# Reading the last accumulators in two steps: first sums behind expert 62, third sums and gates sooner

## The chip, the cores and the metric

The kernel runs on one core of a Trainium2 chip. The metric is the time of one execution on the device, in microseconds: the median of several runs, lower is better. The profile is of one execution more; its span runs from the first to the last instruction in the trace, and the execution's own time is a little longer.

## What is computed

One transformer block on x of 8 batches x 512 tokens x 256 features (float32): a modulated layer norm, attention with 16 heads in a band of 64 tokens to either side, and then a mixture of 64 experts. Cut to what the change touches:

```python
h = layernorm(x) * (1 + cb) + sb                       # 4096 tokens, 256 features
topk_idx, topk_w = route(sigmoid(h @ gate_w.T))         # 8 of 64 experts for each token
buf[e, pos] = h[token]                                 # up to 256 rows for each expert
y = (silu(buf @ w_gate) * (buf @ w_up)) @ w_down       # for each expert: 256x256, 256x256, 128x256
ffn = zeros(n, 256).at[token].add(y_slots * w_slot)    # 8 addends for each token
x = x + gb * ffn                                       # gb: one row of 256 for each batch
```

## The kernel before

Five engines run programs of their own and wait for each other by semaphores. The batches' attention and routing come first (to about 620 us). There the rows that each expert gets are sent to a DRAM tensor `slots_d`, and x1 (the block's input plus the attention's output, divided so that one multiplication with the gates at the end gives the result) is stored as the start of an accumulator in DRAM.

Then the experts run in order, 0 to 63. For each: SP loads its 256 rows (`xg`, line 637), TensorE turns them and multiplies (lines 1382, 1394, 1404), ScalarE and VectorE make `hm`, ScalarE scales the output rows into `ys` (line 1018), and GpSimd adds them to a DRAM accumulator by two indirect DMAs with addition of 128 rows each (`scatter`, line 832; "halves" below). Each half costs GpSimd 1.54 us, which writes the DMA's descriptors. There are three accumulators `acc_d[0..2]`, so that the read-modify-write of one expert needs to wait only for the one before of the same accumulator (`rows_added(pool, same[-1])`). Experts 0 to 53 take them in turn; from 54 on only two are used, even experts `acc_d[0]` and odd ones `acc_d[1]`, so the third one (last added to by expert 53) is finished sooner:

```python
ACC = [e % 3 if e < 54 else e % 2 for e in range(E)]
```

The end adds the three and multiplies with the gates. For each of the 8 batches (512 tokens x 256 features, as a tile of 128 partitions x 1024):

- `f2[b]`: the batch's rows of `acc_d[2]`, the **third sums**. `load_f2` (line 628) loads them in four pieces of 128 KB, for batch b after expert 53 + b has landed.
- `fg`: the gate rows of all batches, one broadcast load of 1 MB (line 656).
- `fa[b][:, 0]` and `fa[b][:, 1]`: the rows of `acc_d[0]` and `acc_d[1]`, **first and second sums**, loaded by `load_f` (line 660) with 512 KB each, 4 KB per partition, after the six last experts have landed.
- VectorE waits for all third sums and gates, then does three operations for each batch, each waiting for the one before through the semaphore `fsum`: first + second (line 1861), + third (1863), x gates (1865).
- SP stores each batch when its gates are in (`store_f`, line 665), and waits at the very end for all stores.

What sets the order here is each engine's own program. SP issues its DMAs one after another in program order (hardware queue q1 in the profile), and a wait in front of one holds all that are behind it. GpSimd's indirect DMAs go by another queue (q0, "software_dynamic"). All queues are served by the same 16 DMA engines.

## Time and profile before

| | before |
|---|---|
| median of 3 runs | 906.13 us (905.16 to 908.19) |
| the profiled execution's own time | 907.57 us |
| its span | 905.8 us |
| mean granted TensorE clock | 0.894 |
| TensorE busy | 681.8 us (75%) |
| VectorE busy | 478.9 us (53%) |
| ScalarE busy | 394.4 us (44%) |
| GpSimd busy | 509.8 us (56%) |
| DMA | 191.47 MB, mean 211 GB/s |

The shares are means over stages that differ: in the attention TensorE is the busy one, in the experts' stage GpSimd, and in the last 33 us VectorE and the DMA engines alone have work. The change is in SP's and VectorE's programs of the last 80 us, so what counts is read there: from the chain of waits (which piece of work released which), the timelines of single engines, and the busy times by stretch.

### The profile page before, as it was taken

The page shows a single profiled execution, that of the slowest core. Times are in us where ns is not written, and L with a number is a line of the kernel's source. Part 1 is how long each engine was busy: PE and PEld are TensorE (multiplying, and loading weights), DVE is VectorE, ACT ScalarE, POOL GpSimd, SP SyncE. Part 2 cuts the span into 40 slices and gives each one's busy share as a digit, 9 for nine tenths or more (in the row PEclk, how much of TensorE's full clock was granted, in tenths as well). Part 3 has the DMA queues.
Part 4 walks back from the last instruction along what each step waited for, and adds up shares of the span by engine and source line. Part 5 has one row for each costly group of instructions (what it writes and reads, how often), then busy time and mean ns, then how long its engine had stood idle before and what let it go on. Part 6 is the DMA issues. An engine that isn't in the chain of part 4 may idle for free.

```text
span 905.8 us, 15461 instructions
## 1 busy us (share of the span) xinstructions
PE 681.8 (75%) x4760; PEld 466.9 (52%) x4787; DVE 478.9 (53%) x1964; ACT 394.4 (44%) x876; POOL 509.8 (56%) x519
## 2 busy tenths in 40 slices
PE   5679899999999999999797942006999888888000
PEld 3335556556566565565455522005888777676000
DVE  3065559869698697786787736201222222222048
ACT  2336566657566566665644511002444333334000
POOL 4000002057577476575767767772788888888810
PEclk9869999999999999999989975557999999999555
DMA  8684896748757577373536794107999998898997
GB/s 325 164 339 164 276 354 211 245 139 271 266 172 259 175 257 254 117 237 123 191 120 182 210 292 120 28 4 224 274 288 266 266 175 160 162 159 160 204 307 318
DMA packets 168334, 191.47 MB, mean 211 GB/s; under 512 B 22137, under 2 KB 150677, under 8 KB 168252
## 3 DMA queue, kind: packets, MB, share of 16 engines
q1 hardware_dynamic: 132220, 134.15, 46.6%
q0 software_dynamic: 30336, 38.03, 20.1%
q10 hardware_dynamic: 5696, 18.30, 5.3%
q8 instruction: 39, 0.64, 0.3%
q14 instruction: 43, 0.35, 0.1%
HBM read 100.64 MB, written 110.67 MB: 233 GB/s over the span
## 4 chain that ended last, share of the span: by engine, by line
PE 47%; POOL 14%; DMA 11%; DVE 10%; issue 9%; ACT 6%; ACTq 1%; SPq 1%; POOLq 0%; DVEq 0%
POOL acc_d L832 8%; PE outT L1171 7%; DMA acc_d<-ys,xg 7%; POOL slots_d L746 5%; PE scoresT L1394 5%; PE scoresT L1151 4%; PE stageA L1092 4%; PE scores L1129 4%; PE scoresT L1155 4%; PE stageA L1110 3%; PE stageC L1212 3%; ACT PT L890 2%; DMA Qs<-MT 2%; DVE junk L1453 2%; PE turns L1181 2%
## 5 line engine op out<-in xcount | busy, mean ns | idle before, releaser
L746 POOL DMA_INDIRECT slots_d<-H,dest x256 | 260.8, 1019 | 155.2 <-issue 87.9
L832 POOL DMA_INDIRECT acc_d<-ys,xg x124 | 191.6, 1545 | 55.0 <-issue 29.2
L1453 DVE CUSTOM_DVE_ANT_0 junk<-scores,mask 128x256 bf16<-128x256 f32 (+1 forms) x512 | 170.9, 387 | 72.1 <-PE scores L1129 70.8
L890 ACT ACTIVATE PT<-scoresT 128x512 f32<-128x512 f32 (+1 forms) x320 | 150.5, 509 | 47.5 <-PE scoresT L1155 45.6
L1394 PE MATMUL scoresT<-xgT,wgu 128*128 128x256 f32 x512 | 125.5, 388 | 17.5 <-ACT xgT L1005 17.4
L1151 PE MATMUL scoresT<-mask,identb 128*128 128x512 bf16 (+1 forms) x320 | 110.3, 345 | 18.7 <-ACT PT L890 14.5
L1394 PEld LDWEIGHTS scoresT<-xgT,wgu 128*128 128x128 f32 x512 | 95.4, 192 | 40.8 <-ACT xgT L1005 27.9
L1155 PE MATMUL scoresT<-Qs,Ks 98*128 98x256 bf16 (+1 forms) x640 | 110.9, 255 | 0.0
L1129 PE MATMUL scores<-Ks,Qs 96*128 96x256 bf16 (+1 forms) x512 | 93.7, 266 | 4.0 <-DVE mrowmax L1453 1.8
L1155 PEld LDWEIGHTS scoresT<-Qs,Ks 98*128 98x128 bf16 x640 | 64.0, 100 | 38.2 <-issue 8.6
L1171 PE MATMUL outT<-PT,Va 128*32 128x256 f32 (+1 forms) x1280 | 80.4, 356 | 1.8
L1842 DVE COPY xgT<-stageA 128x256 f32<-128x256 f32 x32 | 13.6, 425 | 118.2 <-PE stageA L1382 118.2
L874 ACT ACTIVATE parts<-stageA,bqk 128x512 bf16<-128x512 f32 x78 | 53.6, 687 | 42.3 <-PE stageA L1092 37.3
L1382 PE MATMUL scores<-ident,xg 128*128 128x128 f32 x128 | 24.9, 277 | 47.2 <-DMA xg<-slots_d 47.2
L1842 DVE COPY xgT<-stageC 128x256 f32<-128x256 f32 x32 | 13.6, 425 | 75.6 <-PE stageC L1382 75.6
L1151 PEld LDWEIGHTS scoresT<-mask,identb 128*128 128x128 bf16 x320 | 31.8, 99 | 39.8 <-ACT PT L890 22.2
L1005 ACT ACTIVATE xgT<-scores 128x256 f32<-128x256 f32 x64 | 24.7, 386 | 62.5 <-PE scores L1382 62.5
L1129 PEld LDWEIGHTS scores<-Ks,Qs 96*128 96x128 bf16 x512 | 44.4, 99 | 13.1 <-DVE mrowmax L1453 7.0
L1092 PE MATMUL stageA<-hT,wqkv 128*128 128x512 f32 x104 | 50.2, 605 | 0.0
L1171 PEld LDWEIGHTS outT<-PT,Va 128*32 128x32 f32 (+1 forms) x1280 | 28.9, 109 | 40.9 <-issue 25.2
L1018 ACT ACTIVATE ys<-outT,xg 128x256 f32<-128x256 f32 x64 | 26.9, 471 | 52.4 <-DMA acc_d<-ys,xg 45.3
L1018 ACT ACTIVATE ys<-turns,xg 128x256 f32<-128x256 f32 x64 | 26.9, 471 | 50.8 <-DMA acc_d<-ys,xg 43.1
(260 smaller groups left out, 1059.9 us busy)
## 6 DMA issues: line engine op xcount, KB each, us to landing
xg<-slots_d SPq DMA_DIRECT2D x64, 324.0 KB, 4.0
slots_d<-blank ACTq DMA_DIRECT2D x26, 648.0 KB, 5.2
parts_d<-parts SPq DMA_DIRECT2D x32, 384.0 KB, 3.4
Qs<-parts_d SPq DMA_DIRECT2D x96, 128.0 KB
Ks<-parts_d SPq DMA_DIRECT2D x90, 128.0 KB
acc_d<-zero SPq DMA_DIRECT2D x32, 272.0 KB
wgu<-L_ffn_w_gate_dram SPq DMA_DIRECT2D x64, 128.0 KB, 3.6
wgu<-L_ffn_w_up_dram SPq DMA_DIRECT2D x64, 128.0 KB, 3.7
```

The source lines that it names most:

```text
L746: pool.indirect_dma_start(out=slots_d[:, :], in_=H2[bt.par][:, t, :], in_offset=None, out_offset=bass.IndirectOffsetOnAxis(ap=dest[bt.par] ...
L832: pool.indirect_dma_start(out=acc_d[ACC[e]][:, :], in_=ys[e % NY][:, h, :], in_offset=None, out_offset=bass.IndirectOffsetOnAxis(ap=xg[e % ...
L874: sc_.activation(parts[:, j, k, :], bank[:, :], ACT.Identity, scale=SCALE if f < 2 else 1.0, bias=bqk[:, f:f + 1]).then_inc(sems["part"], 1)
L890: sc_.activation(PT[m % NPT][:, :, 0:w], src, ACT.Exp).then_inc(sems["exp"], 1)
L1018: sc_.activation(ys[e % NY][:, h, :], yb[:, h * D:(h + 1) * D], ACT.Copy, scale=xg[e % NX][:, h, D + e:D + e + 1]).then_inc(mo["yc"], 1)
L1092: last = mm(bank[:, :], wqkv[:, k, f * P:(f + 1) * P], hT[:, k, BAND:BAND + S], start=(k == 0), stop=(k == C - 1))
L1129: last = mm(bS[n % 2][:, i * 2 * P + lo:i * 2 * P + hi], q[0:MROW, h, t * P:(t + 1) * P], kk[0:MROW, h, t * P + lo:t * P + hi], start=True ...
L1151: mm(bST[m % 2][:, 0:2 * (hi - lo)].rearrange("p (h q) -> p h q", h=2), identb[:], half.unsqueeze(1).to_broadcast([P, 2, hi - lo]), start= ...
L1155: last = mm(bST[m % 2][:, i * (hi - lo):(i + 1) * (hi - lo)], kk[0:KROWS, h, u * P:(u + 1) * P], q[0:KROWS, h, lo:hi], start=False, stop=T ...
L1171: last = mm(bO[32 * j:32 * j + 32, lo:hi], Va[bt.par][rows, tile_of(u), HQ * g + j, :], PT[m % NPT][rows, i, 0:hi - lo], start=(u == 0), s ...
L1394: last = mm(bST[par][:, a * CAP:(a + 1) * CAP], wgu[e % NW][:, a, k, :], xgT[par][:, k, :], start=(k == 0), stop=(k == C - 1))
L1453: ins = v.tensor_tensor_reduce(out=junk[:, i, lo:hi], in0=bS[n % 2][:, i * 2 * P + lo:i * 2 * P + hi], in1=mask[:, lo:hi], scale=1.0, scal ...
```

## The change

- The third sums' loads wait for expert 53 + 3b//4 instead of 53 + b, that is for 53, 53, 54, 55, 56, 56, 57, 58. The gate rows are loaded at expert 36.
- `f2[0..3]` move to memory that is free from the end of the attention on, `f2[4..7]` to memory behind the experts' buffers, and `fa` lies over weights that are no longer read, with a pair of tiles for each batch as before. The sizes stay.
- The first sums of batches 0 to 3 (from `acc_d[0]`) are loaded once expert 62 has landed, the last one that adds to it. The rest waits for expert 63 as before. First and second sums have semaphores of their own now (the first sums use those of the experts' rows again), so each is waited for alone.
- VectorE adds the third sums to the first ones of batches 0 to 3 before any second sum. Then for each batch b: + second, then the third of batch b + 4, then the gates of b. The list `LAST_SUMS` holds this order for the waits on `fsum`.
- SP issues the remaining loads as second sum of b, first sum of b + 4, and the stores of batches 0 to 3 stand between the loads of batches 4 to 7 instead of behind them.

The number of loads, stores and operations is the same.

```diff
@@ -417,25 +417,39 @@
         end = ExitStack()
         sb = lambda name, shape, dt=F32: sbt(end, name, shape, dt)
         fg = sb("fg", [P, B, D])
-        sb("beyond_the_start", [P, 7656 - B * D])
-        NF = 8
-        f2 = [sb(f"f2_{i}", [P, T, D]) for i in range(B)]
-        fa = [sb(f"fa{i}", [P, 2, T, D]) for i in range(NF)]
+        f2 = [sb(f"f2_{i}", [P, T, D]) for i in range(B // 2)]
+        sb("beyond_the_start", [P, 7656 - B * D - B // 2 * T * D])
+        fa = [sb(f"fa{i}", [P, 2, T, D]) for i in range(B)]
+        sb("beside_experts", [P, NW * 3 * D - B * 2 * T * D + NX * 2 * HW + 2 * C * CAP + 4 * CAP + NY * 2 * D])
+        f2 += [sb(f"f2_{i}", [P, T, D]) for i in range(B // 2, B)]
         end.close()
         eng_moe = dict(
             w_ld=[sem(f"weights_loaded{i}") for i in range(NW)],
-            x_ld=[sem(f"slots_loaded{i}") for i in range(NX)],
+            x_ld=[sem(f"slots_then_first_sums_loaded{i}") for i in range(NX)],
             y_st=[sem(f"rows_added{i}") for i in range(NY)],
             xTp=sem("rows_turned"), xTc=sem("first_features_kept"), xTd=sem("second_features_kept"), gp=sem("gate_up_made"),
             sg=sem("silu_done"),
             hm=sem("hidden_done"), yp=sem("expert_out_made"), yc=sem("expert_out_scaled"),
             f2_ld=sem("third_sums_loaded"),
-            f_ld=[sem(f"sums_loaded{i}") for i in range(NF)], fsum=sem("last_sums"),
+            f_ld=[sem(f"second_sums_loaded{i}") for i in range(B)], fsum=sem("last_sums"),
             f_st=sem("out_stored"),
         )
         mo = eng_moe
 
-        ACC = [e % 3 if e < 54 else e % 2 for e in range(E)]
+        THIRD_ENDS = 54
+        EARLY = 4
+        f0_ld = mo["x_ld"][:B]
+        LAST_SUMS = [("third", b) for b in range(EARLY)]
+        for b in range(B):
+            LAST_SUMS += [("second", b)] + [("third", b + EARLY)] * (b + EARLY < B) + [("gate", b)]
+
+        def last_sum(eng, kind, b):
+            eng.wait_ge(mo["fsum"], LAST_SUMS.index((kind, b)) + 1)
+
+        def first_sum_loaded(eng, b):
+            eng.wait_ge(f0_ld[b], 16 * len(range(b, E, NX)) + 16)
+
+        ACC = [e % 3 if e < THIRD_ENDS else e % 2 for e in range(E)]
         NCONST = 26
         NSET = 4
         BLANKS = 32
@@ -626,7 +640,7 @@
             rows = slots_d.rearrange("(h p e) c -> p h e c", h=2, p=P)
 
             def load_f2(b):
-                rows_added(sp, max(e for e in range(E) if ACC[e] == 2) + b)
+                rows_added(sp, max(e for e in range(E) if ACC[e] == 2) + 3 * b // 4)
                 for t in range(T):
                     sp.dma_start(f2[b][:, t, :], acc_d[2][b * S:(b + 1) * S, :].rearrange("(p t) d -> p t d", p=P)[:, t, :]
                                  ).then_inc(mo["f2_ld"], 16)
@@ -647,34 +661,35 @@
             for e in range(E):
                 if NX <= e + 8 < E:
                     load_slots(e + 8)
+                if e == NW:
+                    sp.dma_start(fg[:], mod_d[:, 4, :].unsqueeze(0).to_broadcast([P, B, D])).then_inc(s_fg, 16)
                 if e + NW < E:
                     sp.wait_ge(mo["yp"], e + 1)
                     load_w(slice(e + NW, e + NW + 1), e)
 
             for b in range(B):
                 load_f2(b)
-            sp.dma_start(fg[:], mod_d[:, 4, :].unsqueeze(0).to_broadcast([P, B, D])).then_inc(s_fg, 16)
-            for e in range(E - NY, E):
+            def load_f(b, k):
+                sp.dma_start(fa[b][:, k], acc_d[k][b * S:(b + 1) * S, :].rearrange("(p t) d -> p t d", p=P)
+                             ).then_inc((f0_ld, mo["f_ld"])[k][b], 16)
+
+            def store_f(b):
+                last_sum(sp, "gate", b)
+                sp.dma_start(out[b].rearrange("(p t) d -> p t d", p=P), fa[b][:, 0]).then_inc(mo["f_st"], 16)
+
+            for e in range(E - NY, E - 1):
                 rows_added(sp, e)
-
-            def load_f(i, n):
-                for k in range(2):
-                    sp.dma_start(fa[n][:, k], acc_d[k][0:N, :].rearrange("(b p t) d -> b p t d", b=B, p=P)[i]
-                                 .rearrange("o p t d -> p (o t) d")).then_inc(mo["f_ld"][n], 16)
-
-            def store_f(i, n):
-                sp.dma_start(out[i].rearrange("o (p t) d -> p (o t) d", p=P), fa[n][:, 0]).then_inc(mo["f_st"], 16)
-
+            for b in range(EARLY):
+                load_f(b, 0)
+            rows_added(sp, E - 1)
             for b in range(B):
-                if b >= NF:
-                    sp.wait_ge(mo["f_st"], 16 * (b - NF + 1))
-                load_f(slice(b, b + 1), b % NF)
-                if b >= NF - 1:
-                    sp.wait_ge(mo["fsum"], 3 * (b - NF + 2))
-                    store_f(slice(b - NF + 1, b - NF + 2), (b + 1) % NF)
-            for b in range(B - NF + 1, B):
-                sp.wait_ge(mo["fsum"], 3 * (b + 1))
-                store_f(slice(b, b + 1), b % NF)
+                load_f(b, 1)
+                if b + EARLY < B:
+                    load_f(b + EARLY, 0)
+                if b >= EARLY:
+                    store_f(b - EARLY)
+            for b in range(B - EARLY, B):
+                store_f(b)
             sp.wait_ge(mo["f_st"], 16 * B)
 
 
@@ -1855,14 +1870,21 @@
 
             dve.wait_ge(s_fg, 16)
             dve.wait_ge(mo["f2_ld"], 16 * B * T)
+
+            def with_third(b):
+                first_sum_loaded(dve, b)
+                v.tensor_tensor(fa[b][:, 0], fa[b][:, 0], f2[b][:], ALU.add).then_inc(mo["fsum"], 1)
+
+            for b in range(EARLY):
+                with_third(b)
             for b in range(B):
-                a = fa[b % NF]
-                dve.wait_ge(mo["f_ld"][b % NF], 32 * (b // NF + 1))
-                v.tensor_tensor(a[:, 0], a[:, 0], a[:, 1], ALU.add).then_inc(mo["fsum"], 1)
-                dve.wait_ge(mo["fsum"], 3 * b + 1)
-                v.tensor_tensor(a[:, 0], a[:, 0], f2[b][:], ALU.add).then_inc(mo["fsum"], 1)
-                dve.wait_ge(mo["fsum"], 3 * b + 2)
-                v.tensor_tensor(a[:, 0], a[:, 0], fg[:, b, :].unsqueeze(1).to_broadcast([P, T, D]), ALU.mult
+                dve.wait_ge(mo["f_ld"][b], 16)
+                last_sum(dve, "third", b)
+                v.tensor_tensor(fa[b][:, 0], fa[b][:, 0], fa[b][:, 1], ALU.add).then_inc(mo["fsum"], 1)
+                if b + EARLY < B:
+                    with_third(b + EARLY)
+                last_sum(dve, "second", b)
+                v.tensor_tensor(fa[b][:, 0], fa[b][:, 0], fg[:, b, :].unsqueeze(1).to_broadcast([P, T, D]), ALU.mult
                                 ).then_inc(mo["fsum"], 1)
 
 
```

**SP's program, the end of the third sums and the `fa` loads, before** (`f2_7` is the third sums' tile of batch 7, `fa0` both tiles of batch 0; `acc_d0`, `acc_d1` are the first and second accumulator, `rows_added3` is the semaphore of expert 63's scatter, `rows_added2` that of expert 62's):

```order
L631 DMA f2_7<-acc_d2 128x256 [waits rows_added0]
L631 DMA f2_7<-acc_d2 128x256 x3
L656 DMA fg<-mod_d 128x8x256
L662 DMA fa0<-acc_d0 128x1024 [waits rows_added1,rows_added2,rows_added0,rows_added3,rows_added5,rows_added4]
L662 DMA fa0<-acc_d1 128x1024
L662 DMA fa1<-acc_d0 128x1024
L662 DMA fa1<-acc_d1 128x1024
L662 DMA fa2<-acc_d0 128x1024
L662 DMA fa2<-acc_d1 128x1024
```

**The same place of SP's program now:**

```order
L645 DMA f2_7<-acc_d2 128x256 [waits rows_added4]
L645 DMA f2_7<-acc_d2 128x256 x3
L673 DMA fa0<-acc_d0 128x1024 [waits rows_added1,rows_added0,rows_added2,rows_added5,rows_added4]
L673 DMA fa1<-acc_d0 128x1024
L673 DMA fa2<-acc_d0 128x1024
L673 DMA fa3<-acc_d0 128x1024
L673 DMA fa0<-acc_d1 128x1024 [waits rows_added3]
L673 DMA fa4<-acc_d0 128x1024
L673 DMA fa1<-acc_d1 128x1024
L673 DMA fa5<-acc_d0 128x1024
```

The gate rows' load has left this place. Four first-sum loads stand ahead of the wait for `rows_added3`, with only the other five semaphores to wait for, and behind it second and first sums alternate, the first ones four batches ahead.

**SP's program, where the stores begin, before:**

```order
L662 DMA fa6<-acc_d0 128x1024
L662 DMA fa6<-acc_d1 128x1024
L662 DMA fa7<-acc_d0 128x1024
L662 DMA fa7<-acc_d1 128x1024
L666 DMA out_dram<-fa0 128x1024 [waits last_sums]
L666 DMA out_dram<-fa1 128x1024 [waits last_sums]
```

**and now:**

```order
L673 DMA fa7<-acc_d0 128x1024
L673 DMA fa4<-acc_d1 128x1024
L678 DMA out_dram<-fa0 128x1024 [waits last_sums]
L673 DMA fa5<-acc_d1 128x1024
L678 DMA out_dram<-fa1 128x1024 [waits last_sums]
L673 DMA fa6<-acc_d1 128x1024
L678 DMA out_dram<-fa2 128x1024 [waits last_sums]
L673 DMA fa7<-acc_d1 128x1024
L678 DMA out_dram<-fa3 128x1024 [waits last_sums]
```

Loads for batches 5, 6 and 7 now stand behind a store each, and each store waits for `last_sums`, that is for gates of VectorE.

**VectorE's program from the last experts' steps on, before:**

```order
L1847 TENSOR_TENSOR hm1<-scoresT1,sg1 128x256 [waits expert_out_made,silu_done]
L1861 TENSOR_TENSOR fa0<-fa0 128x1024 [waits sums_loaded0,third_sums_loaded,gate_rows_loaded]
L1863 TENSOR_TENSOR fa0<-fa0,f2_0 128x1024 [waits last_sums]
L1865 TENSOR_TENSOR fa0<-fa0,fg 128x1024 [waits last_sums]
L1861 TENSOR_TENSOR fa1<-fa1 128x1024 [waits sums_loaded1]
L1863 TENSOR_TENSOR fa1<-fa1,f2_1 128x1024 [waits last_sums]
L1865 TENSOR_TENSOR fa1<-fa1,fg 128x1024 [waits last_sums]
```

**and now:**

```order
L1862 TENSOR_TENSOR hm1<-scoresT1,sg1 128x256 [waits expert_out_made,silu_done]
L1876 TENSOR_TENSOR fa0<-fa0,f2_0 128x1024 [waits slots_then_first_sums_loaded0,third_sums_loaded,gate_rows_loaded]
L1876 TENSOR_TENSOR fa1<-fa1,f2_1 128x1024 [waits slots_then_first_sums_loaded1]
L1876 TENSOR_TENSOR fa2<-fa2,f2_2 128x1024 [waits slots_then_first_sums_loaded2]
L1876 TENSOR_TENSOR fa3<-fa3,f2_3 128x1024 [waits slots_then_first_sums_loaded3]
L1883 TENSOR_TENSOR fa0<-fa0 128x1024 [waits last_sums,second_sums_loaded0]
L1876 TENSOR_TENSOR fa4<-fa4,f2_4 128x1024 [waits slots_then_first_sums_loaded4]
L1887 TENSOR_TENSOR fa0<-fa0,fg 128x1024 [waits last_sums]
L1883 TENSOR_TENSOR fa1<-fa1 128x1024 [waits last_sums,second_sums_loaded1]
L1876 TENSOR_TENSOR fa5<-fa5,f2_5 128x1024 [waits slots_then_first_sums_loaded5]
L1887 TENSOR_TENSOR fa1<-fa1,fg 128x1024 [waits last_sums]
```

Four additions of third sums are now in front, each waiting only for its own first sum (the first also for third sums and gates); then each batch's three operations have an operation on another tile between the first and the last of them.

## Rows read from the trace of the kernel before

**Rows 1.** Chain of waits, 840 to 906 us; columns: start us, us, what.
```profile
862.56 5.71 DMA acc_d<-ys,xg
...
868.73 4.57 DMA fa<-acc_d
...
901.50 1.22 DVE fa L1865
```

**Rows 2.** Line 666, the two last stores of `out`: from issue to landing.
```profile
DMA to landing us min/median/max: 2.6/2.6/2.7
```

**Rows 3.** Timeline of VectorE, last stage: start us, us, engine, line, operation, tiles.
```profile
873.41 1.23 DVE L1861 TENSOR_TENSOR fa<-fa 128x1024 f32<-128x1024 f32 x1 [35.16 <-DMA fa<-acc_d]
874.67 1.22 DVE L1863 TENSOR_TENSOR fa<-fa,f 128x1024 f32<-128x1024 f32 x1
875.93 1.23 DVE L1865 TENSOR_TENSOR fa<-fa,fg 128x1024 f32<-128x1024 f32 x1
877.07 1.22 DVE L1861 TENSOR_TENSOR fa<-fa 128x1024 f32<-128x1024 f32 x1
```

**Rows 4.** Stretches: length, busy PE, PEld, DVE, ACT, POOL, clock, DMA share, GB/s.
```profile
840.00:850.00 10.00, 0.00 (x0) 0.00 (x0) 0.00 (x0) 1.68 (x4) 8.21 (x6) 0.52 1.02 212
...
866.00:868.40 2.40, 0.00 (x0) 0.00 (x0) 0.00 (x0) 0.00 (x0) 0.00 (x0) 0.50 0.27 42
...
880.00:892.00 12.00, 0.00 (x0) 0.00 (x0) 11.80 (x11) 0.00 (x0) 0.00 (x0) 0.50 1.02 409
892.00:898.00 6.00, 0.00 (x0) 0.00 (x0) 5.86 (x6) 0.00 (x0) 0.00 (x0) 0.50 1.01 415
```

**Rows 5.** Timeline of GpSimd, experts 60 to 63, with the idle time before each.
```profile
848.88 1.54 POOL L832 DMA_INDIRECT acc_d<-ys,xg  x1 [0.57 <-DMA acc_d<-ys,xg]
...
854.44 1.54 POOL L832 DMA_INDIRECT acc_d<-ys,xg  x1 [0.30 <-issue]
857.02 1.54 POOL L832 DMA_INDIRECT acc_d<-ys,xg  x1 [1.04 <-DMA acc_d<-ys,xg]
858.87 1.54 POOL L832 DMA_INDIRECT acc_d<-ys,xg  x1 [0.30 <-issue]
860.71 1.54 POOL L832 DMA_INDIRECT acc_d<-ys,xg  x1 [0.30 <-issue]
```

**Rows 6.** Line 631, third-sum loads: count, ns, first and last start; last row: landing.
```profile
L631 SPq DMA_DIRECT2D f<-acc_d x8: 319/432/485, 840.8 to 844.7; - x8
...
L631 SPq DMA_DIRECT2D f<-acc_d x8: 319/434/478, 848.6 to 852.0; - x8
...
DMA to landing us min/median/max: 2.7/3.8/5.0
```

**Rows 7.** Line 832, expert 60's two halves: count, ns, starts; landing.
```profile
L832 POOL DMA_INDIRECT acc_d<-ys,xg x2: 1542/1544/1545, 848.9 to 850.7; - x2
...
DMA to landing us min/median/max: 6.0/6.0/6.0
```

**Rows 8.** Line 832 from 810 to 820 us: landing.
```profile
DMA to landing us min/median/max: 3.8/3.9/5.1
```

**Rows 9.** Landing of expert 62's second half (line 832); then line 656, the gate rows.
```profile
DMA to landing us min/median/max: 8.0/8.0/8.0
...
L656 SPq DMA_DIRECT2D fg<-mod_d x1: 436/436/436, 858.6 to 858.6; - x1
...
DMA to landing us min/median/max: 8.1/8.1/8.1
```

**Rows 10.** Line 832, the halves at 841.2, 843.1 and 844.9 us: landing.
```profile
DMA to landing us min/median/max: 4.8/5.4/5.5
```

**Rows 11.** Line 662, the sixteen loads of `fa`: starts and landing.
```profile
L662 SPq DMA_DIRECT2D fa<-acc_d x16: 319/442/1047, 868.4 to 876.2; - x16
...
DMA to landing us min/median/max: 3.7/10.3/15.7
```

**Rows 12.** The scatters' DMA queue from 860 to 906 us: packets, MB, share.
```profile
q0 software_dynamic: 560, 0.51, 7.6%
```

## Prediction

> **What bounds the kernel now.** I read three things in this order: the chain of waits of the last 66 us, the timelines of GpSimd and VectorE in the same stretch, and the busy times by stretch.
>
> The chain [rows 1] ends in three parts. First GpSimd alone: its scatters follow one another until expert 63's second half, which begins at 862.56 and lands 5.71 us later, at 868.27. Then a load: SP issues the sixteen loads of `fa` from 868.4, and VectorE's first addition starts at 873.41, when the second of them has landed. Then VectorE alone: 24 operations on 128x1024 tiles, to 902.72, and 3.1 us more for the last store and the end of the span at 905.82 (a store lands 2.6 to 2.7 us after its issue there [rows 2]).
>
> VectorE's rhythm [rows 3]: an operation takes about 1.22 us. One that waits for the one just before it starts 1.26 us after that one's start (873.41 to 874.67 to 875.93). One that does not (the next batch's first sum, 877.07) starts 1.14 us after. So a batch takes 3.66 us, eight take 29.3.
>
> The DMA engines stand just under that [rows 4]: 409 GB/s from 880 to 892 (loads), 415 from 892 to 898 (stores), with VectorE busy 98% of both. 16 loads and 8 stores of 0.52 MB at 0.41 MB/us are 30.7 us. So both would have to shrink for the end to come sooner, and both do. Between 866 and 868.4 the engines moved 42 GB/s: unused time that the change can fill.
>
> Before that end GpSimd is the bound: a scatter every 1.85 us, unless an earlier one of the same accumulator lands late. Such a wait cost 0.74 us at 857.02 (idle 1.04 in place of 0.30) and 0.27 at 848.88 [rows 5].
>
> **Part by part.** *1. Third sums and gates read sooner.* The third sums' loads move from after experts 53 ... 60 to after 53, 53, 54, 55, 56, 56, 57, 58, the gate rows' from 858.6 to expert 36. The number of DMAs stays. Before, eight loads fell from 840.8 to 844.7 and eight from 848.6 to 852.0 [rows 6], and four behind these; now twelve fall from 840.8 to about 846, four at 848.6, none later. What follows:
> - The two halves of expert 60 (848.9 and 850.7) landed after 6.0 us [rows 7], beside the loads up to 852. With four of these gone I take 5.1 us or less for the second, the upper end of a quiet stretch [rows 8]. Then expert 62 no longer waits: GpSimd is free at 855.98 + 0.30, and its first half starts at 856.3 instead of 857.02: **-0.7 us**. The other end is no gain.
> - Expert 62's second half landed after 8.0 us, beside the gate rows' load, itself 8.1 us [rows 9]. With that gone I take 3.9 us, the median of the quiet stretch [rows 8]: issue 858.1, landing 862.0. The other end is 8.0 again, a rival below.
> - The loads up to 846 fall on experts 58 and 59, which land after 4.8 to 5.5 us already [rows 10]. A half is free to land 5.25 us after its start (3 x 1.85 - 0.30) before the next of its accumulator is held up, so they are at the edge. I cost this at nothing; what that edge hides is in the rivals.
> - At expert 36 the gate rows' load lies beside scatters. There three accumulators take turns, so a landing has 5.25 + 3.7 = 8.95 us, and 8.0 fits: nothing.
>
> *2. Four first-sum loads once expert 62 has landed.* They are issued from 862.1 to 863.9. The first `fa` load took 3.7 us, the sixteenth landed at 876.2 + 15.7 = 891.9, hence 1.32 us for each further one [rows 11]. Alone, the first early load would land at 865.8. They share the engines with expert 63's scatter, whose second half now starts at 861.8. From 860 on, the scatters' queue took 7.6% of 45.8 us for three halves [rows 12], about 1.2 us each; some 1.5 us of it are left when the early loads begin. I put all of it before them: landings at 867.3, 868.6, 869.9, 871.3. The ends are 0 and, if the scatter suffers too, a rival below.
>
> Expert 63 itself: 861.8 + 5.7 (as before, beside the rest of the gate load) = 867.5. Then the second sums' loads are issued. One would land 3.7 us later, at 871.2, but it is fifth in the queue: 871.3 + 1.32 = 872.6. So the queue sets it, and the scatter may be 1.4 us later at no cost.
>
> *3. VectorE.* It does the third sums of batches 0 to 3 as the loads land (1.22 us each, at 867.4, 868.7, 870.0, 871.4): off the path, since the loads are slower. The first second sum starts at 872.7, against 873.41 for the first sum before. Twenty operations are left, not 24, in the order second, third of b+4, gate. None of these waits for the one just before it, so the pitch is 1.14 throughout: 3.42 us for each of four batches, 13.7 in all. The last four have second and gate only: 1.26 + 1.14 = 2.40 each. From the start of the first second sum to the end of the last gate: 13.7 + 3 x 2.40 + 1.26 + 1.22 = 23.4. A slip of 0.2 is added where batch 4's first sum lands (sixth, 873.9) just as it is wanted. Last gate: 872.7 + 0.2 + 23.4 = 896.3 instead of 902.72.
>
> The rows show the pitch falling from 1.26 to 1.14 us where nothing waits on the operation before [rows 3]. The Trainium skill ("VectorE: DVE Perf Modes", section "The DRAIN you can't avoid") says that the next operation does not start until the pipe is empty, and that leaving out semaphores gains nothing. By that rule all twenty would keep the longer pitch, and the end would come 1.8 us later. I go by the rows. Apart from that rule, twenty at 1.26 (25.2 us in place of 23.4) is my upper bound, for the two waits that each second sum now carries: +1.8.
>
> *4. The queue and SP's order.* Thirteen loads are ahead of the first store; the last of them lands at 867.3 + 12 x 1.32 = 883.1. SP then holds the loads for batches 5, 6 and 7 behind stores that wait for gates 0, 1 and 2 (876.4, then 3.4 us apart). They are numbers 15, 17 and 19, landing at 885.8, 888.4 and 891.1, and wanted at 889.0, 891.4 and 893.8. Cover: 2.7 us. All 24 transfers end by 867.3 + 23 x 1.32 = 897.7 at the queue's pace, while the last store, issued behind the last gate, would land at 899.1: hidden, with 1.4 us of cover. Without it the end would follow the queue.
>
> **The sum.** 896.3 + 3.1 = 899.4 against 905.8: **-6.4 us**. The profiled execution took 907.57 us (1.75 beyond its span) and stands 0.16% above the median of 906.13, from which I subtract: **899.7**.
>
> **Rivals.**
> *A. The bunched third sums hold up scatters.* If expert 58's second half takes 8.0 us as the worst one did [rows 9], it lands at 851.1, and expert 60 starts at 851.35 instead of 848.88: +2.5, 902.2 in all. For: twelve loads in a row, landings at the edge already. Against: a half of the same loads fell there before, for 5.5 at most.
> *B. Expert 63 is held behind the early loads.* If its rows move only when these 2.1 MB have, it lands at 871.3 + 1.2 = 872.5, the next load at 876.2, VectorE starts 3.6 us later: 903.3. For: expert 62's second half landed at 866.9, just behind the gate rows at 866.7 [rows 9]. Against: its first half landed long before them. The Trainium skill ("DMA: Bandwidth & Descriptors", "Queues, rings and completion order") has each engine go round its queues a packet at a time; by that, B would not come out in full. No row of before shows 4 KB packets beside a scatter.
> *C. The early loads are not early.* If expert 62 takes 8.0 us for another reason than the gate load, it lands at 866.1, and the fifth load 3.1 us later than I sum: 902.8.
> *D. Slower: loads and stores in turn.* Before, all loads stood ahead of all stores. From 882.3 on the change moves 3 loads and 8 stores, 5.8 MB, mixed. At 212 GB/s, what the mixed reads and writes of 840 to 850 reached [rows 4], they take 27.2 us, to 909.5, and the span ends at 910.8: 911.1, slower. It decides below 260 GB/s (by over 0.3% below 232). Against: those are 1 KB pieces, and the full rate held from loads into stores at 892.
>
> **How the numbers follow.** Forecast 0.75, A 0.07, B 0.08, C 0.07, D 0.03. About 0.3% (2.7 us, so 903.4) is what a measurement here can tell. Low end: no share for the scatter (-1.4, then expert 63's landing binds) and the spread of the runs (-1.0): 897.3. High end: +1.8 (pitch), +0.7 (no gain at 857) and 0.7 of spread: 902.9, which takes in A and C; B and D lie outside. Faster: the forecast, A, C and part of B, 0.92; within 0.3%: the rest of B and mixtures, 0.05; slower: D, 0.03.
>
> **What would show it.** In the changed profile: expert 62's first half near 856.3 without the long idle; four `fa` loads near 862; four third sums before 872.6; second, third, gate at a pitch of 1.14; the last gate near 896.3 and the end 3.1 us behind. A: idle times on GpSimd between 846 and 856. B: expert 63 landing after 8 us and more. C: early loads issued past 865. D: VectorE idle for the loads of batches 5 to 7, or a last store that lands later than 2.7 us. Gaps of 1.26 in the triples would make the pitch wrong.

## The result, and the profile after

The changed kernel took 903.96 us in the median of 9 runs (902.42 to 905.78), the kernel before 907.82 in 9 runs beside it (905.16 to 909.23). The ratio worked out from all these runs is 0.9967, 95% interval [0.9954, 0.9979]: 3.0 us faster, where 6.4 were forecast. The two medians alone lie 3.9 us apart, so the gain is 3 to 4 us by either way of reading it. The profiled execution of the change took 905.78 us, its span is 904.0.

The span alone misleads by 1.3 us. GpSimd's first scatter began at 629.32 in it, at 628.06 in the profile before, and no instruction ahead of that point differs. From the first scatter on, 277.8 us became 274.7: -3.1 us, as in the timings. Below, times that are compared between profiles are counted from the first scatter or from the start of expert 63's second half.

The chain of waits of the changed kernel, last 66 us (start us, us, what), beside [rows 1]:

```profile
865.15 8.71 DMA acc_d<-ys,xg
...
873.88 0.32 SPq L673
...
874.24 4.53 DMA fa<-acc_d
...
899.72 1.22 DVE fa L1887
```

Expert 63's second half starts at 865.15 and lands after 8.71 us (5.71 before). Only then does SP issue the first load of the second sums. GpSimd's timeline, beside [rows 5] (the first three rows are the first halves of experts 57, 59 and 61, the others expert 62's halves and expert 63's second one):

```profile
839.27 1.54 POOL L847 DMA_INDIRECT acc_d<-ys,xg  x1 [0.79 <-DMA acc_d<-ys,xg]
...
847.94 1.54 POOL L847 DMA_INDIRECT acc_d<-ys,xg  x1 [1.58 <-DMA acc_d<-ys,xg]
...
855.90 1.54 POOL L847 DMA_INDIRECT acc_d<-ys,xg  x1 [0.88 <-DMA acc_d<-ys,xg]
...
859.60 1.54 POOL L847 DMA_INDIRECT acc_d<-ys,xg  x1 [0.30 <-issue]
861.45 1.54 POOL L847 DMA_INDIRECT acc_d<-ys,xg  x1 [0.30 <-issue]
...
865.15 1.54 POOL L847 DMA_INDIRECT acc_d<-ys,xg  x1 [0.31 <-issue]
```

Expert 62 no longer waits, as forecast, but experts 57, 59 and 61 do: 0.49, 1.28 and 0.58 us beyond the usual 0.30, 2.35 us in all against 1.0 before. Landings of line 847, the halves that begin at 861.45 (expert 62) and 865.15 (expert 63), beside [rows 8, 9]:

```profile
DMA to landing us min/median/max: 3.9/3.9/3.9
...
DMA to landing us min/median/max: 8.7/8.7/8.7
```

VectorE's timeline, beside [rows 3]:

```profile
870.53 2.42 DVE L1876 TENSOR_TENSOR fa<-fa,f 128x1024 f32<-128x1024 f32 x2 [29.88 <-DMA fa<-acc_d]
873.65 2.55 DVE L1876 TENSOR_TENSOR fa<-fa,f 128x1024 f32<-128x1024 f32 x2 [0.69 <-DMA fa<-acc_d]
877.52 1.22 DVE L1883 TENSOR_TENSOR fa<-fa 128x1024 f32<-128x1024 f32 x1 [1.32 <-DMA fa<-acc_d]
878.79 1.23 DVE L1876 TENSOR_TENSOR fa<-fa,f 128x1024 f32<-128x1024 f32 x1
879.93 1.22 DVE L1887 TENSOR_TENSOR fa<-fa,fg 128x1024 f32<-128x1024 f32 x1
881.07 1.22 DVE L1883 TENSOR_TENSOR fa<-fa 128x1024 f32<-128x1024 f32 x1
...
891.29 1.22 DVE L1883 TENSOR_TENSOR fa<-fa 128x1024 f32<-128x1024 f32 x1
892.54 1.23 DVE L1887 TENSOR_TENSOR fa<-fa,fg 128x1024 f32<-128x1024 f32 x1
893.68 1.22 DVE L1883 TENSOR_TENSOR fa<-fa 128x1024 f32<-128x1024 f32 x1
```

The four third sums are done in the shadow of the loads. The first second sum starts at 877.52, 12.4 us after expert 63's second half began. From there the order works as summed: starts 1.14 us apart in the triples (878.79, 879.93, 881.07), 1.25 and 1.14 in the pairs (891.29, 892.54, 893.68), and no wait for a load behind the first one. The last gate ends at 900.94, 23.4 us after 877.52; its store lands 2.7 us after its issue, as [rows 2]:

```profile
DMA to landing us min/median/max: 2.7/2.7/2.7
```

The stretches (columns as in [rows 4]): loads and stores in turn move at 391 GB/s, little under the 409 of before and far above the 260 at which the slower rival began, so that one is out; and between 873.9 and 875.2, after expert 63 has landed and before the next load moves, the engines stand at 91 GB/s. The unused time between 866 and 868.4 [rows 4] was not filled, it was moved.

```profile
873.90:875.20 1.30, 0.00 (x0) 0.00 (x0) 1.20 (x2) 0.00 (x0) 0.00 (x0) 0.50 0.46 91
880.00:892.00 12.00, 0.00 (x0) 0.00 (x0) 12.00 (x12) 0.00 (x0) 0.00 (x0) 0.50 1.02 391
892.00:898.00 6.00, 0.00 (x0) 0.00 (x0) 5.90 (x6) 0.00 (x0) 0.00 (x0) 0.50 1.03 419
```

The DMA queues (packets, MB, share of the 16 engines) show how expert 63 was held. GpSimd's instruction for its second half ended at 866.69. From 867 to 870 the scatters' queue q0 does not appear at all; SP's early loads have the engines to themselves:

```profile
q1 hardware_dynamic: 234, 0.88, 90.3%
```

Only from 870 to 873.9 its 144 packets move, beside the loads:

```profile
q1 hardware_dynamic: 316, 1.13, 74.6%
q0 software_dynamic: 144, 0.13, 20.9%
```

Two things add up here. The rows of the half begin late: 5.2 us after the half's start, where they begin 2.1 us after it in e3 below, which has no early loads. And they then move slowly beside the loads: 3.2 us from the first to the last, against 1.4 in e3.

### The profile page after: what moved, and what is told of

Same layout as the page of the kernel before. It is cut to its first block, busy times and chain, and to the rows that moved or that the text cites. A ratio compares the mean times of both kernels' runs of the same rounds, so it can differ in the third digit from the quotient of the medians.

```text
span 904.0 us, 15468 instructions
## 1 busy us (share of the span) xinstructions
PE 681.5 (75%) x4760; PEld 467.5 (52%) x4787; DVE 478.2 (53%) x1964; ACT 395.1 (44%) x876; POOL 509.4 (56%) x519
## 4 chain that ended last, share of the span: by engine, by line
PE 48%; POOL 14%; DVE 11%; issue 10%; DMA 10%; ACT 5%; ACTq 1%; SPq 1%; POOLq 0%; DVEq 0%
POOL acc_d L847 8%; PE outT L1186 7%; DMA acc_d<-ys,xg 6%; PE scoresT L1409 5%; POOL slots_d L761 5%; PE stageA L1107 5%; PE scoresT L1166 4%; PE scores L1144 4%; PE scoresT L1170 4%; PE stageA L1125 3%; PE stageC L1227 3%; ACT PT L905 2%; DVE junk L1468 2%; PE turns L1196 1%; PE stageC L1245 1%
```

## Experiments

The ratios come from 6 to 12 executions of each kernel, the other columns from one profiled execution each. "Start" is the start of expert 63's second half after the first scatter, "landing" the time from there to its landing, "VectorE" the time from the same start to the first second sum.

| kernel | ratio to before, 95% interval | start | landing | VectorE |
|---|---|---|---|---|
| before | | 234.5 | 5.7 | |
| the change | 0.9967 [0.9954, 0.9979] | 235.8 | 8.7 | 12.4 |
| e5, the same | 0.9953 [0.9937, 0.9969] | 234.6 | 8.6 | 12.3 |
| e13, the same | 0.9954 [0.9933, 0.9976] | 234.3 | 9.3 | 13.1 |
| e2, third sums as before | 0.9938 [0.9917, 0.9958] | 234.5 | 8.4 | 12.3 |
| e6, as e2 | 0.9941 [0.9922, 0.9960] | 233.7 | 7.8 | 11.3 |
| e14, as e2 | 0.9921 [0.9895, 0.9947] | 235.1 | 8.2 | 12.1 |
| e3, no early loads | 0.9965 [0.9948, 0.9981] | 234.5 | 3.8 | 12.9 |
| e1, third sums and gates only | 0.9979 [0.9963, 0.9995] | 234.6 | 3.9 | |
| e4, gates only | 0.9975 [0.9960, 0.9990] | 235.0 | 3.7 | |
| e7, third sums at once | 0.9953 [0.9930, 0.9975] | 234.8 | 9.2 | 12.8 |
| e15, as e7 | 0.9970 [0.9955, 0.9985] | 235.0 | 8.5 | 12.1 |
| e9, two early loads | 0.9972 [0.9957, 0.9988] | 235.1 | 7.8 | 11.4 |
| e10, held, third sums as before | 0.9933 [0.9910, 0.9957] | 234.5 | 3.8 | 12.6 |
| e11, held | 0.9950 [0.9928, 0.9971] | 234.3 | not recorded | 12.6 |
| e8, pieces of 1 KB | one execution, 904.87 us | 235.1 | 8.3 | 12.5 |
| e12, one batch's third sums | one execution, 900.58 us | 233.5 | 8.8 | 12.8 |

### Parts of the change alone

**e4**, the kernel before with the gate rows loaded at expert 36:

```diff
+                if e == NW:
+                    sp.dma_start(fg[:], mod_d[:, 4, :].unsqueeze(0).to_broadcast([P, B, D])).then_inc(s_fg, 16)
...
-            sp.dma_start(fg[:], mod_d[:, 4, :].unsqueeze(0).to_broadcast([P, B, D])).then_inc(s_fg, 16)
```

> The kernel before with the gate rows loaded at expert 36 alone. Theory (the gate load beside experts 62 and 63 held them up): 62's second half lands after about 4 us instead of 8.0, 63's after 4.0 instead of 5.7: -1.7 us, ratio 0.998. Rival (the third sums of expert 60's turn or GpSimd itself did it): landings of 8 and 5.7 us stay, ratio 1.000.

Timeline of GpSimd in e4 (expert 62's first half, expert 63's second) and, below it, the landings of the second halves of 62 (859.62) and 63:

```profile
857.78 1.54 POOL L833 DMA_INDIRECT acc_d<-ys,xg  x1 [1.00 <-DMA acc_d<-ys,xg]
...
863.32 1.54 POOL L833 DMA_INDIRECT acc_d<-ys,xg  x1 [0.30 <-issue]
...
DMA to landing us min/median/max: 4.0/4.0/4.0
...
DMA to landing us min/median/max: 3.7/3.7/3.7
```

4.0 and 3.7 us instead of 8.0 and 5.7: the theory holds, and the ratio 0.9975 is its 0.998. Moving the gate load is worth about 2 us by itself (2.3 by the ratio, 1.7 by the medians). The 1.00 of idle ahead of 857.78 shows that expert 62's wait has nothing to do with the gates.

**e1**, the same and the third sums sooner:

```diff
-                rows_added(sp, max(e for e in range(E) if ACC[e] == 2) + b)
+                rows_added(sp, max(e for e in range(E) if ACC[e] == 2) + 3 * b // 4)
```

> The kernel before with one part of the change: third sums loaded after experts 53, 53, 54, 55, 56, 56, 57, 58 and the gate rows at expert 36; the end as before. Theory (the bunched third sums hold up scatters, the gate load no longer does): GpSimd waits about 2.3 us in all between experts 56 and 63 instead of 1.0, so expert 63's second half starts 1.3 us later, and lands after 4.0 us instead of 5.7: -0.4 us, ratio 0.9996. Rival (the later scatters in the changed kernel are chance): GpSimd waits 0 to 1.0 us, 63 lands after 4.0: -1.7 to -2.4 us, ratio 0.998.

Ratio 0.9979, GpSimd's waits 1.15 us: between the two, nearer to the rival. It gains nothing over e4.

**e3**, the change with the first sums' loads behind expert 63:

```diff
             for e in range(E - NY, E - 1):
                 rows_added(sp, e)
+            rows_added(sp, E - 1)
             for b in range(EARLY):
                 load_f(b, 0)
-            rows_added(sp, E - 1)
```

> The changed kernel with the four first-sum loads issued after expert 63 has landed, ahead of the second sums' loads; nothing else. Theory (the early loads hold up expert 63's scatter by as much as they save): 63's second half lands after about 4.0 us instead of 8.7, the fifth load 3.7 + 4 x 1.32 = 9.0 us after that, so VectorE's first second sum starts 13.0 us after the half's start instead of 12.4: 0.6 us slower than the changed kernel, ratio to before 0.9973. Rival (63 landed late for another reason, and the early loads were worth their 5 us): 63 still takes 8 us or more, the whole is 4 to 5 us slower than the changed kernel, ratio 1.001 to 1.002.

The theory's numbers for the profile came out: expert 63 landed after 3.8 us, SP began at 866.21, and VectorE had its four third sums and then the first second sum 12.9 us after the half's start (862.35), 0.5 us later than the change's first profile. The ratio 0.9965 tells the same within its interval: level with the first timing of the change (0.9967), 1.0 us and more behind the repeats (0.9953, 0.9954). SP's and VectorE's timelines of e3:

```profile
866.21 6.47 SPq L673 DMA_DIRECT2D fa<-acc_d  x13
```

```profile
870.28 4.94 DVE L1876 TENSOR_TENSOR fa<-fa,f 128x1024 f32<-128x1024 f32 x4 [31.94 <-DMA fa<-acc_d]
875.28 1.22 DVE L1883 TENSOR_TENSOR fa<-fa 128x1024 f32<-128x1024 f32 x1
```

So the four early loads, the part that the change is named for, are worth between nothing and 1 us. By the sum they would have gained 2.0 (10.9 instead of 12.9); holding the scatter takes back most of it. The rival, that they are worth 4 to 5 us, is out.

### How the early loads hold the scatter

**e9**, two early loads:

```diff
-        EARLY = 4
+        EARLY = 2
```

> The changed kernel with two first sums read early instead of four. If each early load holds expert 63's scatter for its own 1.2 us, 63's second half lands after 6.2 to 6.4 us (3.8 with none, 8.7 with four). VectorE's first second sum then starts 10.0 to 10.2 us after that half's start instead of 12.4, but two third sums more are left behind it: six batches of 3.42 and two of 2.40 us, 25.4 instead of 23.4. The end lies 38.5 us after the half's start against 38.85: 0.3 us faster than the change, not to be told from it. Rival (the hold is all or nothing, a matter of the queue being fed at all): 8 us or more with two as well, 1.5 to 2 us slower than the change.

Both expectations fell. The half landed after 7.8 us with two loads as well, so the hold is not 1.2 us for each load; but VectorE started at 11.4, so it is not the whole of the rival either. And the end came later in the profile than either had it: from the first second sum to the last gate's end VectorE took 27.7 us, not 25.4, because it waited again for loads. Its timeline in e9, the operations with a wait in front:

```profile
874.65 1.23 DVE L1883 TENSOR_TENSOR fa<-fa 128x1024 f32<-128x1024 f32 x1 [3.07 <-DMA fa<-acc_d]
...
889.45 1.23 DVE L1883 TENSOR_TENSOR fa<-fa 128x1024 f32<-128x1024 f32 x1 [0.93 <-DMA fa<-acc_d]
...
893.59 1.23 DVE L1883 TENSOR_TENSOR fa<-fa 128x1024 f32<-128x1024 f32 x1 [0.49 <-DMA fa<-acc_d]
```

With two early, each of the first stores has two loads behind it instead of one, and loads that SP holds behind stores come late. The cover that I had put at 2.7 us for the change is not there in this order. So the ratio of 0.9972, 1.7 us behind e5 beside it, is the rival's number, but not by the rival's cause.

**e8**, 1 KB pieces for batches 0 to 3 (third sums, first and second sums, stores alike):

```diff
+        LAY = ("(p t) d -> p t d", "(t p) d -> p t d")
...
-                sp.dma_start(fa[b][:, k], acc_d[k][b * S:(b + 1) * S, :].rearrange("(p t) d -> p t d", p=P)
+                sp.dma_start(fa[b][:, k], acc_d[k][b * S:(b + 1) * S, :].rearrange(LAY[b < EARLY], p=P)
```

> The changed kernel with the rows of batches 0 to 3 laid out so that their loads and stores in the end stage are 1 KB pieces instead of 4 KB. If the size of the pieces is what holds expert 63's second half: it lands after 5 to 6.5 us instead of 8.7, as scatters beside the third sums' 1 KB loads do. If it is the bytes queued ahead: 8 us or more as well. The loads themselves are slower in 1 KB pieces (some 300 GB/s), so the whole may be up to 3 us slower.

8.3 us: the size of the pieces is not what holds the scatter. Nor do the bytes queued ahead set the length of the hold by themselves, since e9 with half of them had 7.8. In the eleven profiles with early loads the first row of the half moves 4.2 to 5.2 us after the half's start and the last one after 7.4 to 9.0; in the five without (e1, e3, e4, e10, e11) it is 2.1 and 3.3 to 3.6. What ends the hold, no run shows: another hardware queue for the early loads, or other sizes than 512 KB, was not tried.

**e10 and e11**, the early loads held until the first half of expert 63 has landed, e10 with the third sums read as before, e11 sooner:

```diff
             for e in range(E - NY, E - 1):
                 rows_added(sp, e)
+            sp.wait_ge(mo["half"], 16)
             for b in range(EARLY):
                 load_f(b, 0)
-            rows_added(sp, E - 1)
+            sp.wait_ge(mo["y_st"][(E - 1) % NY], 32 * ((E - 1) // NY) + 16)
...
+                        ).then_inc(mo["half"] if e == E - 1 and h == 0 else mo["y_st"][e % NY], 16)
```

> The changed kernel with the third sums read as before, and the four early loads held until the first half of expert 63's scatter has landed (a semaphore of its own), about 2 us after the second half's start instead of 0.3. Theory (rows of a scatter that find 4 KB loads already queued wait for them, about 3 us; rows that were first don't): the second half lands after 4 to 5 us instead of 8.4, and VectorE's first second sum starts 10.9 to 11.2 us after that half's start instead of 12.4: 1.3 us faster than without the hold, ratio to before 0.992 to 0.993. Rival (every load beside it costs the scatter the same): the half still lands after 8 us or more, and the later loads make it 0 to 1.7 us slower than without the hold, ratio 0.994 to 0.996.

> The same hold, with the third sums read sooner as in the change. Theory: 4 to 5 us for the second half, 1.3 us faster than the change, ratio to before 0.9945. Rival: as in the run before, 0 to 1.7 us slower than the change. Beside the run before it also prices the bunched third sums a third time: 0.5 us (GpSimd's waits 1.4 instead of 0.9) if they cost what the profiles so far show in the mean, 2 us if the first pair of timings was right.

In e10 expert 63 landed after 3.8 us:

```profile
DMA to landing us min/median/max: 3.8/3.8/3.8
```

The landing in e11 is missing from its trace, but its rows moved from 2.1 to 3.3 us after the half's start, as in e10. That half of the theory is shown: rows that are not behind queued loads are not held. The other half fell. While the rows moved, the loads hardly did: 0.08 MB in 2 us (queues of e10 from 861.4 to 863.4):

```profile
q0 software_dynamic: 144, 0.13, 56.1%
q1 hardware_dynamic: 19, 0.08, 29.9%
```

The first early load, issued at 861.44, let VectorE begin only at 866.77, and the first second sum started 12.6 us after the half, no sooner than in the change:

```profile
866.77 5.17 DVE L1879 TENSOR_TENSOR fa<-fa,f 128x1024 f32<-128x1024 f32 x4 [32.10 <-DMA fa<-acc_d]
872.01 1.22 DVE L1886 TENSOR_TENSOR fa<-fa 128x1024 f32<-128x1024 f32 x1
```

So with four loads ahead, either the scatter waits for loads or the loads for the scatter, and VectorE starts between 11.3 and 13.1 us after the half began in every one of these kernels, e3 included. Ratios 0.9933 and 0.9950 are those of the same kernels without the hold (0.9921 to 0.9941, 0.9953 to 0.9967) within their intervals.

### What reading the third sums sooner costs

**e2**, the change with the third sums as before:

```diff
-                rows_added(sp, max(e for e in range(E) if ACC[e] == 2) + 3 * b // 4)
+                rows_added(sp, max(e for e in range(E) if ACC[e] == 2) + b)
```

> The changed kernel with the third sums loaded as before (one batch after each of experts 53 to 60). Theory (bunching costs): GpSimd waits about 1.0 us instead of 2.3, the whole is 1.3 us faster than the changed kernel, ratio to before 0.995. Rival (the waits come from the total of the loads, not from their place): 2 us of waits stay, ratio 0.9967 as for the change. In both, expert 63's second half lands after 8 to 9 us beside the early loads.

0.9938: 2.6 us better than the first timing of the change, twice what the theory asked (1.0 us by the medians). So the pair was run again, with an extreme, **e7**, all 32 loads behind expert 53 (`... == 2))` without `+ 3 * b // 4`):

> The changed kernel itself once more, beside the next two on one chip, for the question whether the bunched third sums cost anything. If they do (theory A): 1 to 3 us slower than with the third sums read as before, and GpSimd's waits from expert 53 on over 2 us. If they don't (the 2.3 us of waits in the first profile of the change were chance): within 1 us of it, waits of 0.9 to 1.5 us, ratio to before 0.995 to 0.996. In both, expert 63's second half lands after 8.4 to 8.9 us.

> The changed kernel with the third sums read as before, a second time: GpSimd's waits 0.9 to 1.5 us as in the two profiles with this order of loads and a moved gate load, ratio 0.994 to 0.996 by both theories; what counts is its distance to the change and to the next kernel.

> The changed kernel with all 32 third-sum loads in one go behind expert 53: the bunching at its most. If bunching costs, every half of experts 55 to 58 lands after 6 to 8 us and GpSimd waits 3 us or more in all: 1 to 3 us slower than the change. If not (the loads cost the scatters a fixed sum, wherever they are), landings of up to 6.5 us between experts 54 and 57, 3.8 us from 58 on, and waits of 1 to 1.5 us: within 0.5 us of the change.

Here the pair was 1.1 us apart by the ratios (0.9953, 0.9941) and 0.2 by the medians, and e7 equal to the change. GpSimd's timeline in e7, where a wait ended by a landing stands before experts 56, 57, 58 and 59:

```profile
833.39 1.54 POOL L847 DMA_INDIRECT acc_d<-ys,xg  x1 [0.45 <-DMA acc_d<-ys,xg]
...
837.21 1.54 POOL L847 DMA_INDIRECT acc_d<-ys,xg  x1 [0.44 <-DMA acc_d<-ys,xg]
...
841.29 1.54 POOL L847 DMA_INDIRECT acc_d<-ys,xg  x1 [0.68 <-DMA acc_d<-ys,xg]
...
845.61 1.54 POOL L847 DMA_INDIRECT acc_d<-ys,xg  x1 [0.93 <-DMA acc_d<-ys,xg]
```

The waits sum to 1.3 us: not the 3 us of bunching at its worst. **e12** leaves 28 of the 32 loads out, so batches 1 to 7 of its output lack their own third sums:

```diff
-            for b in range(B):
-                load_f2(b)
+            load_f2(0)
...
-                v.tensor_tensor(fa[b][:, 0], fa[b][:, 0], f2[b][:], ALU.add).then_inc(mo["fsum"], 1)
+                v.tensor_tensor(fa[b][:, 0], fa[b][:, 0], f2[0][:], ALU.add).then_inc(mo["fsum"], 1)
```

> The changed kernel with the third sums of batch 0 alone loaded, and used for all eight batches (28 of 32 loads left out, so batches 1 to 7 of the output lack their own third sums). If the third sums' loads cause GpSimd's waits: none between experts 55 and 63, landings of 3.7 to 5 us, expert 63's second half starts 1.0 us earlier against the first scatter than in the kernel before (233.5 instead of 234.5 us after it). If the waits have another source: 0.9 to 1.5 us of them stay.

No scatter waited, and the halves from 830.0 on landed after 3.7 to 3.9 us save the last, held by the early loads as ever (line 846 in e12):

```profile
L846 POOL DMA_INDIRECT acc_d<-ys,xg x17: 1543/1543/1544, 830.0 to 859.5; - x17
...
DMA to landing us min/median/max: 3.7/3.8/8.8
```

Expert 63's second half started at 233.5, 1.0 us sooner than before: the third sums' loads cause the waits. In every other profile, too, that start is 233.4 or 233.5 plus the waits of GpSimd from expert 53 on, so the waits are all that moving these loads can gain. They sum to 1.0 us in the profile before, and to 0.2 to 1.7 in the five others with the third sums as before. A third round of the pair and a second of the extreme:

> The changed kernel a third time, beside the next two on one chip. Four pairs so far (the change, its repeat, the gates' move alone and the held loads, each with the third sums sooner and as before) put reading them sooner at 0.0004 to 0.0029 of the time dearer, 1.4 us in the mean. If that is real: ratio to before 0.995 to 0.9965 and over 0.8 us slower than the next kernel once more, with GpSimd's waits above its. If it is chance: within 0.5 us of the next kernel or faster.

> The changed kernel with the third sums read as before, a third time: ratio to before 0.9935 to 0.9945 if reading them sooner costs 1.4 us, 0.995 to 0.996 if the two are alike.

> All third-sum loads behind expert 53, a second time. If what costs is that loads stand close together, this one is the dearest of the three by 1 us and more over the change (ratio 0.996 to 0.997); if the loads cost the scatters a fixed sum wherever they stand, it is within 0.5 us of the change (it was at the same ratio, 0.9953, beside it).

0.9954, 0.9921 and 0.9970: the sooner reading is again the dearer one, and e15 is 1.5 us behind e13, where e7 had been level with e5. Over all five pairs (the change and e2, e5 and e6, e13 and e14, e1 and e4, e11 and e10) the ratios differ by 0.0029, 0.0012, 0.0033, 0.0004 and 0.0017, always the same way, 0.0019 in the mean or 1.7 us (a t interval over the five is 0.0004 to 0.0034). The medians of the same executions are 1.0, 0.2, 2.2, -0.2 and 1.8 us apart: 1.0 in the mean, an interval of -0.3 to 2.3, and not always the same way. The first pair also compares two separate rounds of timing. The profiles do not show it: in the eight with the third sums sooner the last half starts 234.8 us after the first scatter in the mean, in the six with them as before 234.6, and each kind spreads over 1.5 us. Their waits are 0.8 to 2.35 us, 1.3 in the mean, against 0.2 to 1.7, 1.1 in the mean. One profile of each kernel can't resolve this. No timing shows a gain from reading them sooner. That it costs 1 to 2 us is likely but not shown, and whether it does so through GpSimd's waits stays open.

## Why the prediction was wrong

Counted from the first scatter, the forecast had the end at 271.3 us; the three profiles of the change ended at 274.7, 273.3 and 273.9, that is 3.4, 2.0 and 2.5 us later. The first two steps below, less the 0.2 us of slip, make up these differences. By the steps of the prediction:

- **"Expert 63 itself: 861.8 + 5.7 ... So the queue sets it, and the scatter may be 1.4 us later at no cost."** This step failed. The half took 8.7 us (8.6 and 9.3 in the repeats), 3.0 more, which used up the 1.4 of cover and put VectorE's start at 12.4 us after the half instead of 10.9: 1.5 us (1.4 and 2.2 in the repeats). Rival B named the place; its full price (10.7 us to the landing) was too high, since the rows do move beside the last of the loads. That the measured 903.96 lies near B's 903.3 is partly luck: B has 3.6 us behind one cause, the hold cost 1.5, and the next step adds most of the rest. The error was to take the 5.7 us of a half beside the rest of the gate load for a half beside four newly queued loads. The Trainium skill ("DMA: Bandwidth & Descriptors", "Queues, rings and completion order") has each engine take turns, packet by packet, between the queues that it has work for. From 870 to 873.9 the trace agrees, with both queues moving. From 867 to 870 one queue had 90.3% and the other none: it agrees there only if the rows had not yet reached the engines, which the trace doesn't tell. GpSimd's instruction had ended at 866.69, and in e3 the first row moves 0.6 us after that end.
- **"-0.7 us" for expert 62's wait.** This step failed as well. It was taken as a gain on its own, with the denser loads at nothing. The wait went, and others came ahead of experts 57, 59 and 61. The last half was forecast 233.7 us after the first scatter; the profiles have 235.8, 234.6 and 234.3: 0.5 to 2.1 us. 233.5 is what a kernel without 28 of the loads reaches (e12), so the forecast had all but removed the waits by moving their cause. The first profile of the change, with 235.8, was the worst of the three, and the gap to the forecast in it owes part of its size to that. The edge that was named (5.25 us) was right, and a landing at an edge must not be costed at nothing.
- **The gate load** was right: 3.9 us for expert 62's second half as forecast, 2 us in e4.
- **VectorE** was right: pitch 1.14, 23.4 us to the last gate; the slip of 0.2 did not come. The Trainium skill ("VectorE: DVE Perf Modes", "The DRAIN you can't avoid") has the next start wait for the emptied pipe, but adds that an operation which is not held back starts earlier. The triples agree with the addition, an operation of 1.22 us being followed after 1.14; the prediction had read only the first half of it as the rule.
- **The queue and SP's order** were right for the change: no wait for batches 5 to 7, full rate in turns of loads and stores (391 and 419 GB/s), last store 2.7 us. The four early loads landed 5.3, 6.6, 8.5 and 9.8 us after the half's start, where 5.5, 6.8, 8.1 and 9.5 were forecast. Rivals C and D did not come; e9 shows that the cover in SP's order is thin.
- **Two slips in the working** changed little. [rows 12] was read as three halves of 1.2 us each; its 560 packets are 3.9 halves of 144, so 0.9 each, and the early loads could have been put some 0.3 us sooner. And D has the end 1.3 us behind the last landing, where the main sum has 0.3.

By parts, from the ratios: moving the gates 2.3 us (e4); reading the third sums sooner minus 0.4 (e4 to e1) to minus 1.7 (the mean of the pairs, not shown beyond doubt); VectorE's order together with SP's new order and the moved tiles, which were not tried apart, 1.3 (e1 to e3; 2.2 between their profiles); the early loads 0 to 1 (e3 against the change's three timings). The lowest ratios are those of the change with the third sums as before: 0.9938, 0.9941 and 0.9921, and with the hold 0.9933.

## What to carry to other kernels

A transfer that is started early to fill idle DMA time may hold the one that everything waits for. Ask first what is still to be issued on the other queue, and compare with a kernel that leaves the early start out. An edge (a landing just inside its slack) is a cost with a sign, not zero: where loads are only moved, their waits move with them. In-place operations on one engine gain from an operation on another tile between two dependent ones: here 0.11 us for each, without a byte less.

## What the runs showed of the hardware

- Behind loads queued on SP's queue, expert 63's second half took 7.8 to 9.3 us in the eleven profiles that had such loads (four or two); it landed after 3.7 to 3.9 us in e1, e3, e4 and e10. It was nearly alike for 1 MB and 2 MB queued (7.8 in e9; 7.8 to 9.3) and for pieces of 1 KB and 4 KB (8.3 in e8). When the half was first, the loads waited for it instead: in e10 the first load landed 5.2 us after its issue, against 3.9 in e3.
- The stretch from the start of the span to the first scatter, the same instructions in all, took between 624.9 and 629.7 us in seventeen profiles. That is more than anything this change moves.
